# A state-space mixer between two transformer blocks: table work placed earlier, own tiles ahead of the states, the scan in two halves

### Which function is being tuned?

```python
x = x + 0.5 * ffn(layernorm(x))     # 2 layers: windowed attention (8 heads of 64, window 64), gated MLP
x = x + ssm(layernorm(x))           # the mixer
x = x + 0.5 * ffn(layernorm(x))
...
def ssm(h):
    x, z = split(in_proj(h))                          # 256 channels each
    x = silu(causal_conv4(x) + conv_b)
    dtA = exp(log_dt)[:, None] * (A_re + 1j * A_im)   # 256 channels x 16 states
    dB = (exp(dtA) - 1) / A
    K = 2 * real(einsum('hn,hnl->hl', C * dB, exp(dtA[:, :, None] * ell)))
    y = causal_convolution(x, K) + D_skip * x
    return out_proj(y * silu(z))
```

### Which lines change?

- `PIECE_OPS` places the 24 operations of `table_op` in steps 18 to 33: three in steps with k % 4 == 1, one in the others (before: steps 27 to 35, six of them in step 35). The pieces lie in other parts of the arena.
- The powers get three operations in the steps with an up projection (before none there), ahead of `gate_blocks`; `spread_powers` moves from step 22 to 14, `coefficients` from 23, 24 and 26 to 15, 16 and 17.
- The mixer's norms of chunks 0 and 1 (numbers 11 and 12) move from the head of the mixer into steps 32 and 33 of block 0, in banks 0 and 1, ahead of that step's up projection. The last inner norm is now number 13, the mixer's chunk 2 number 14.
- The mixer starts with the matmuls of the taps. The z projections of chunks 0 and 1 come ahead of the x projections, with four banks in turn.
- Own tiles 0 and 1 come ahead of the states, 2 and 3 among them, 4 and 5 behind them, in six banks; 6 and 7 among the far tiles. The ring of Toeplitz buffers has 11 (before 13).
- All copies of `vring` are on ScalarE (before every other one on VectorE). States go to two banks in turn.
- VectorE multiplies the states of each quarter by their coefficients and scans each half by itself.
- The rotary table and the projection weights of block 1 are loaded by layer, behind all far tiles.

```diff
-PIECES = ((0, 0), (0, 1), (0, 2), (1, 1), (1, 2), (0, 3), (1, 0), (1, 3))
-PIECE_OPS = {27: 2, 28: 2, 30: 2, 31: 2, 32: 4, 33: 3, 34: 3, 35: 6}
+PIECES = tuple((c, at) for c in range(2) for at in range(4))
+PIECE_OPS = {k: 3 if k % 4 == 1 else 1 for k in range(18, 34)}
...
-TRING = 13
+TRING = 11
-MIX_N = (11, 12, 13, 15)
+MIX_N = (11, 12, 14, 15)
+X_FIRST = 2
...
         def macaron_pe(pe, m):   # ups
-                pe.wait_ge(s_yn, inner_norm(m, c) + 1)
+                pe.wait_ge(s_yn, MIX_N[1] + 1 if m == 0 and c == LCHUNKS - 2 else inner_norm(m, c) + 1)
...
+                if m == 0 and k == 33:
+                    norm_var(pe, MIX_N[0], QB)
+                    norm_var(pe, MIX_N[1], KB)
                 if live(k - 4):
                     out_project(k - 4, k)
                 if live(k - 3):
                     context(k - 3, k)
+                if m == 0 and k == 32:
...
+                    norm_center(pe, MIX_N[0], QB, main(0))
+                    norm_center(pe, MIX_N[1], KB, main(1))
+                if m == 0 and k == 33:
+                    norm_spread(pe, MIX_N[0], QB)
+                    norm_spread(pe, MIX_N[1], KB)
...
         def macaron_dve(dve, m):
-                if ups_at(k) is not None:
-                    gate_blocks(dve, c0 + ups_at(k))
+                if m == 0 and k == 33:
+                    norm_scale(dve, MIX_N[0], QB, xcols(xa, 0))
+                    norm_scale(dve, MIX_N[1], KB, xcols(xa, 1))
                 if m == 0:
-                    for _ in range(0 if k < 3 or ups_at(k) is not None else 2 if k < 9 else 1):
+                    for _ in range(0 if k < 3 else 2 if k < 9 else 3 if ups_at(k) is not None else 1):
...
-                    if k == 22:
+                    if k == 14:
                         spread_powers(dve)
-                    elif k == 23:
-                        coefficients(dve, 0)
...
+                    elif 15 <= k <= 17:
+                        coefficients(dve, k - 15)
                     for _ in range(PIECE_OPS.get(k, 0)):
                         table_op(dve, piece)
                         piece += 1
+                if ups_at(k) is not None:
+                    gate_blocks(dve, c0 + ups_at(k))
...
         def mixer_pe(pe):
+            own_tile(0)
+            own_tile(1)
+            pe.wait_ge(s_fin, LCHUNKS)
+            v_transposes(0)
+            v_transposes(1)
+            pe.wait_ge(s_silu, 8)
+            for n in range(VUNITS):
+                if n + 2 < VUNITS:
+                    v_transposes(n + 2)
+                states(n)
+                if n < 4:
+                    project_in(12 + n)
+                elif n in (8, 12):
+                    pe.wait_ge(s_silu, 4 * CHUNKS)
+                    own_tile(n // 4)
+            pe.wait_ge(s_ve, VUNITS)
+            own_tile(4)
+            own_tile(5)
+            pe.wait_ge(s_ur, GR // GC)
+            for q in range(GR // 4):
+                far_tiles(q)
+                if 1 <= q < 3:
+                    own_tile(q + 5)
                 if q:
                     to_tokens(q - 1)
...
         def mixer_dve(dve):
+            for hf in range(2):
+                own_states(2 * hf)
+                own_states(2 * hf + 1)
+                scan(hf)
...
         def mixer_sync(sp):
             sp.wait_ge(s_kd, 64)
-            sp.wait_ge(s_pv, RUN)
+            sp.wait_ge(s_wo, RUN)
             for g in range(GR):
                 if g >= TRING:
                     sp.wait_ge(s_tg, g - TRING + 1)
-                elif g == 6:
-                    sp.wait_ge(s_e, len(PIECES))
                 elif g == 7:
                     sp.wait_ge(s_fin, LCHUNKS)
-                elif g == 11:
-                    sp.wait_ge(s_u, VUNITS)
```

More of the change, by code:

```diff
@@ L140, in build, with powers @@
         sqf = take(2, CHUNK)
[L142 to L145, removed]
+        ROT_AT, QKV_AT = XT_AT, XT_AT + DEPTH * T
+        HS_AT, SQ_AT = E_AT + 3 * GC * P, E_AT + 3 * GC * P + T
+        block_at = lambda at: arena[:, at:at + GC * P].rearrange("p (a b) -> p a b", a=GC)
+        e_t = [block_at(at) for at in (E_AT, E_AT + GC * P, E_AT + 2 * GC * P, ROT_AT, ROT_AT + GC * P, QKV_AT,
+                                       HS_AT, HS_AT + GC * P)]
+        def powers(c, g):
+            return e_t[4 * c + g // GC][:, g % GC, :]
+        vring = [arena[:, SQ_AT + i * CHUNK:SQ_AT + (i + 1) * CHUNK].rearrange("p (a b) -> p a b", a=4)
+                 for i in range(VRING)]
+        toep = [block_at(at) for at in (SQ_AT + 2 * GC * P, ROT_AT + T, ROT_AT + T + GC * P, QKV_AT + GC * P,
+                                        QKV_AT + 2 * GC * P, WT_AT, QKV_AT + 3 * GC * P,
+                                        XS_AT, XS_AT + GC * P, XS_AT + 2 * GC * P, XS_AT + 3 * GC * P)]
+        take = carver(V_AT, XS_AT)
         x_tok = take(DIN // 2, 4, TILES)
[L147 to L150, removed]
         xs = vk.rearrange("p (a b c) -> p a b c", a=2, b=TILES)
@@ L226, in build @@
         s_rotd = sem("s_rotd")
+        s_rotr = [sem(f"s_rotr{l}") for l in range(DEPTH)]
         s_init = sem("s_init")
@@ L290, in build @@
         s_vt = sem("s_vt")
[L291 to L292 removed]
+        s_ve = sem("s_ve")
         s_kk = sem("s_kk")
@@ L379, in inner_norm @@
         def inner_norm(m, c):
-            return NORMS * m + CHUNKS + c + (CHUNKS - 1 if m == 0 and c == LCHUNKS - 1 else 0)
+            return NORMS * m + CHUNKS + c + (2 if m == 0 and c == LCHUNKS - 1 else 0)
         def norm_at(m, k):
@@ L747, in gelus @@
                 gelu_blocks(act, c0 + c)
-                if m == 0 and c == 3:
+                if m == 0 and c == 1:
                     wf = w_t.rearrange("p c g t -> p c (g t)")
@@ L789, in rotate @@
                 t, s, l = t0 + i, i % TILES, i // TILES
-                if m == 0 and j == 0 and s == 0:
-                    dve.wait_ge(s_rotl[l], 1)
+                if j == 0 and s == 0:
+                    dve.wait_ge(s_rotr[l] if m else s_rotl[l], 16 if m else 1)
                 if j == 0 and t > 1:
@@ L881, in macaron_dve @@
                     row_max(k - 2)
+                if m == 0 and k == 33:
+                    norm_vare(dve, MIX_N[0], QB)
+                    norm_vare(dve, MIX_N[1], KB)
                 if live(k):
@@ L948, in macaron_pool @@
                     norm_pow(pool, norm_at(m, k)[0])
+                if m == 0 and k == 33:
+                    norm_pow(pool, MIX_N[0])
+                    norm_pow(pool, MIX_N[1])
                 if live(k):
@@ L1131, in table_op @@
             if op == 0:
[L1132 to L1137, removed]
+                if n in (3, 4):
+                    dve.wait_ge(s_rk, TILES)
+                    dve.wait_ge(s_rotd, 16)
+                elif n >= 5:
+                    dve.wait_ge(s_v, (TILES, TILES + 8, RUN)[n - 5])
                 dve.tensor_tensor(o4, left(0), right(c), ALU.mult)
@@ L1156, in rotary, with unit, unit_bank, x_bank @@
             last.then_inc(s_rotl[l], 1)
[L1159 to L1164, removed]
+        def unit(i):
+            if i < X_FIRST:
+                return i, 2
+            if i < X_FIRST + 2 * CHUNKS:
+                return divmod(i - X_FIRST, 2)
+            if i < 3 * CHUNKS:
+                return i - 2 * CHUNKS, 2
+            return i - 3 * CHUNKS, 3
+        def unit_bank(i):
+            return bank[(4, 5, 0, 1)[i % 4]] if i < X_FIRST + 2 * CHUNKS else bank[4 + i % 2]
+        def x_bank(j):
+            return (bank[3], bank[7])[j % 2]
         def v_unit(n):
@@ L1169, in v_unit, with project_in @@
             return b, c, half
+        OWN = [bank[i] for i in (2, 3, 4, 5, 6, 7)]
         def mixer_pe(pe):
             last_c = LCHUNKS - 1
[L1173 to L1194, removed]
-                    pe.wait_ge(s_yn, MIX_N[c] + 1)
-                if u > 1:
-                    pe.wait_ge(s_silu, u - 1)
-                bk = bank[4 + u % 2]
+            def project_in(i):
+                c, e = unit(i)
+                if i < X_FIRST or (i < X_FIRST + 2 * CHUNKS and e == 0):
+                    pe.wait_ge(s_yn, MIX_N[c] + 1)
+                if i >= X_FIRST + 2 * CHUNKS:
+                    pe.wait_ge(s_silu, i - 1)
+                elif i > 3:
+                    pe.wait_ge(s_silu, i - 3)
+                bk = unit_bank(i)
                 at = col(c)
@@ L1207, in project_in, with x_to_tokens @@
                 last.then_inc(s_in, 1)
[L1209 to L1215, removed]
-                last.then_inc(s_xt, 1)
[L1218 to L1227, removed]
+            def x_to_tokens(j):
+                c, e = divmod(j, 2)
+                pe.wait_ge(s_silu, X_FIRST + j + 1)
+                if j > 1:
+                    pe.wait_ge(s_xe, j - 1)
+                for i in range(4):
+                    last = pe.transpose(x_bank(j)[:, i * P:(i + 1) * P], xs[:, e, 4 * c + i, :], ident)
+                last.then_inc(s_xt, 1)
             pe.wait_ge(s_cb, 1)
```

(169 more changed lines are left out.)

90 lines of the change are left out of this document (32 added, 58 removed).

### What does the profiler show before the change?

How to read it: one execution, slowest core, us unless ns; L and a number is a source line. 1 busy time by engine, 2 the same in 40 slices (tenths; PEclk the granted TensorE clock), 3 DMA queues, 4 the chain that set the end, 5 groups by cost and what they waited for, 6 DMA issues and landing times. The chain is left out here.

```text
span 947.2 us, 22947 instructions
## 1 busy us (share of the span) xinstructions
PE 844.4 (89%) x8896; PEld 552.8 (58%) x8896; DVE 618.7 (65%) x1183; ACT 589.7 (62%) x1749; POOL 506.2 (53%) x239
## 2 busy tenths in 40 slices
PE   4799999999889897789996878999999999999866
PEld 2476666667465555455565634666667666665642
DVE  3689787978597979452053048787767667687621
ACT  1477878778767675423421205888778787878642
POOL 4988676767566663030000009986767586676400
PEclk9999999999999999779997989999999999999987
DMA  6133321212111111003629701211212112111100
GB/s 206 49 88 88 112 57 24 46 35 46 23 35 24 35 24 34 1 12 82 170 81 289 259 12 34 57 46 24 47 35 46 35 34 46 24 46 24 35 24 32
DMA packets 55551, 57.29 MB, mean 60 GB/s; under 512 B 5226, under 2 KB 40468, under 8 KB 55188
## 3 DMA queue, kind: packets, MB, share of 16 engines
q1 hardware_dynamic: 55444, 55.84, 22.6%
HBM read 27.25 MB, written 3.41 MB: 32 GB/s over the span
## 5 line engine op out<-in xcount | busy, mean ns | idle before, releaser
L922 POOL TENSOR_TENSOR arena<-arena 128x1024 f32<-128x1024 f32 x64 | 151.0, 2360 | 154.9 <-DVE arena L801 154.0
L929 POOL TENSOR_TENSOR rn<-smax,exp_half 128x16 f32<-128x16 f32 x64 | 186.9, 2920 | 22.2 <-DVE smax L840 19.4
L739 ACT ACTIVATE arena<-bank,mx 128x128 f32<-128x128 f32 x512 | 180.5, 402 | 2.3 <-DVE mx L810 2.2
L704 ACT ACTIVATE arena<-bank 128x512 f32<-128x512 f32 x128 | 77.0, 602 | 137.9 <-DVE arena L801 137.8
L365 POOL TENSOR_TENSOR rstd<-vare,exp_half 128x4 f32<-128x4 f32 x28 | 28.7, 1028 | 240.8 <-DVE vare L359 240.8
L937 POOL TENSOR_TENSOR arena<-arena,rn 128x1024 f32<-128x1024 f32 x64 | 128.4, 2006 | 5.0
L739 ACT ACTIVATION_READ_ACCUMULATOR arena<-bank,mx 128x1 f32 x512 | 124.7, 244 | 0.0
L799 DVE TENSOR_TENSOR arena<-bank,arena 128x512 f32<-128x512 f32 x128 | 87.4, 683 | 16.3 <-PE bank L472 15.4
L822 DVE TENSOR_TENSOR arena<-arena,rsum 128x512 f32<-128x512 f32 x128 | 96.5, 795 | 2.2
L810 DVE TENSOR_REDUCE mx<-bank 128x4 f32<-128x512 f32 x128 | 82.1, 683 | 23.4 <-PE bank L528 22.3
L413 PE MATMUL bank<-arena,w 128*128 128x512 f32 (+1 forms) x192 | 88.6, 610 | 0.8 <-DVE arena L376 0.8
(11 more groups left out here) (167 smaller groups left out, 1490.9 us busy)
## 6 DMA issues: line engine op xcount, KB each, us to landing
vk<-vk SPq DMA_DIRECT2D x128, 128.0 KB, 2.3
arena<-kpad SPq DMA_DIRECT2D x32, 512.0 KB, 7.3
arena<-xa SPq DMA_DIRECT2D x32, 128.0 KB, 2.4
arena<-xb SPq DMA_DIRECT2D x32, 128.0 KB, 2.3
arena<-in_wqkv SPq DMA_DIRECT2D x4, 768.0 KB, 4.9
rotd<-arena SPq DMA_DIRECT2D x1, 2048.0 KB, 8.5
arena<-rotd SPq DMA_DIRECT2D x1, 2048.0 KB, 9.0
x_main<-in_x SPq DMA_DIRECT2D x4, 256.0 KB, 3.8
```

Of the source, the lines that this page charges most:

```text
L704: act.activation(sq[t % 2][:, at:at + INNER], bk[:, :], ACT.Square).then_inc(s_to, 1)
L739: last = act.activation(prob[:, r, j, :], SC[r][:, j * P:(j + 1) * P], ACT.Exp, bias=mx[:, 4 * r + j:4 * r + j + 1], accum_out=esum[:, t % ...
L922: pool.tensor_tensor(t1[t % 2], t1[t % 2], t2[t % 2], ALU.add).then_inc(s_add, 1)
L929: pool.tensor_tensor(rn[:, :], smax[:, t % 2, :], exp_half[:, :], ALU.pow).then_inc(s_rn, 1)
```

### How long did it take before?

| what | before |
|---|---|
| median of 3 runs | 951.07 us (950.54 to 958.59) |
| the profiled execution, its time | 948.96 us |
| the profiled execution, its span | 947.2 us |
| PE busy | 844.4 us (89%) |
| VectorE (DVE) busy | 618.7 us (65%) |
| ScalarE (ACT) busy | 589.7 us (62%) |
| GpSimd (POOL) busy | 506.2 us (53%) |
| mean granted clock of TensorE (PE) | 0.959 |

### Did it help?

Faster: a run takes 2.9% less time than it did.

The changed kernel took 923.23 us (median of 4 runs, 921.67 to 930.89) beside 950.81 us of the kernel before (950.36 to 958.59): a ratio of 0.971, 95% interval 0.963 to 0.978. Timed once more it took 925.32 us (918.05 to 931.31) beside 950.62 us, ratio 0.973 (0.966 to 0.980). The profiled execution of the changed kernel took 922.57 us, its span is 920.8 us.

A forecast was written before the change was run, and what follows sets the result against it. A chain of single waits was taken to set the pace at the end of block 0 and in the mixer; 30 us gained less 4 added gave 26 us, so 925 us, range 911 to 940.

The forecast's parts named there:

- The end of block 0: Tail of block 0: nine table operations and two norms leave it, up projection starts near 415 instead of 428.2, about 12 us.
- The steps of block 0: Steps 18 to 33: twelve table operations one to a step, twelve in VectorE's gelu wait; the loop should hardly change.
- 3 us lost to the norms: Step 33 of block 0: the two norms moved there hold up its up projection by some 3 us.
- The rival of the forecast: Steps 18 to 33: VectorE sets the pace, adding 29 us against 26 gained, 954 us or more; slower by over 1%: 0.04.
- The mixer behind the last up projection: Mixer: scan covered by states and tiles, 10 us; late-transfer waits, 2 to 3 us, and some 5 us of low clock go.
- the scan's wait: Mixer: first half of scan under the states, six own and four far tiles cover the second; 10 us gained.
- late transfers: Mixer: early own tiles release Toeplitz buffers sooner, so waits for late transfers, 2 to 3 us, go.
- low clock: Mixer, 500 to 540 us: some 5 us of low clock go as Toeplitz buffers are released earlier.
- Block 1: Block 1, after the mixer: the prediction names no gain and no cost there.

### Why the time was forecast right, and which of its terms were not

The forecast was 925 us (911 to 940) and the time is 923.2 us. The direction held, and so did the main idea that late table work and waits in the mixer held TensorE up. That the total came within 2 us is luck: the end of block 0 and its steps gave about 14 us more than forecast, the mixer and block 1 about 13 to 17 less. The main cause of the gain is the table work's earlier place: with its late step list put back alone, the changed kernel took 942.2 us instead of 923.2, and its trace shows 19 to 20 us of it, 7 to 8 up to the up projection of step 33 and 11.6 between that and the last one. (By the ratios to the kernel before, 0.983 beside 0.971, it is about 12 us.)

- *The end of block 0, forecast: 12 us.* The stretch from the up projection of step 33 to the last one fell from 44.8 to 26.1 us, by 18.7. Nine table operations of 1.22 us (11 us) had stood ahead of the last norms and the taps. In the kernel with the late list, TensorE stood idle 8.7 us until the last of them ended, and ran the taps at little more than half the speed behind that idle time (6.55 us for 3.68, granted clock 0.55). The forecast counted the wait and left this second effect out; before the change the granted clock was 0.84 and 0.78 in this stretch, after it 1.00. The norms add to it: put back at the head of the mixer, they made this stretch 8.6 us longer and the steps before it 3 to 4 us shorter, so by the traces moving them is worth 4 to 5 us net; the times alone do not show it (ratio 0.971 with and without).
- *The steps of block 0, forecast: no change for the table work, 3 us lost to the norms.* They became 4 to 5 us shorter although the norms cost the 3 to 4. The forecast counted operations: as many stood in steps without an up projection before as after. These traces show that it matters how many stand in one step. With one in a step and three ahead of the gates, the four steps from 25 to 29 take 43.6 us, beside 42.4 to 42.7 in block 1 of the kernel before, which has no table work: some 7 us of operations cost about 1. With two in each of steps 27 and 28 the same four steps took 48.1 us, in the changed kernel with the late list; 1.4 us of the 4.5 more are waits of TensorE, and 3.0 us are longer busy time at a granted clock of 0.93 instead of 1.00. The rival of the forecast, that VectorE paces the steps and each operation counts in full, does not hold for the changed kernel. With two to a step it does: 4.9 us of operations cost 5 to 6.
- *The mixer behind the last up projection, forecast: 17 to 18 us, from the scan's wait (10), late transfers (2 to 3) and low clock (5).* This is the step that failed: 6.0 us came. The two waits did go: before, TensorE waited 10.3 us for the scan and 2.4 for loads, after for neither. What the forecast put at nothing is what the loads cost where they now run, beside the states and own tiles: TensorE waits 8.0 us there that have no releaser (before: 0.9). With the loads beyond the ring left out, 1.5 are left and the stretch takes 100.3 us, 14.5 less than before the change. The 5 us for the clock did not come as a net gain either: TensorE's time outside its waits is 100.2 us before and 100.3 after. The granted clock rose from 0.94 to 0.98 in the mean of the stretch, but work moved in: two x projections of 3.6 us each stood ahead of the last up projection before and stand behind it now, and the taps (3.7 us) and two z projections (2 us) went the other way. The early own tiles pay by starting the loads 20 us earlier: with own tiles 0 to 5 all behind the states there was no wait for the scan either, but 13.1 us of waits for loads, and the stretch took 121.0 us, more than the 114.8 before the change. So the scan's wait and the loads lay over one another, and taking the scan's wait away alone would have bought little.
- *Block 1, forecast: unchanged.* From the output's transposes to the end the trace of after is 5.5 us longer, the repeat 1.8. Of the 5.5, 3.3 us lie between the first query projection of block 1 and its first up projection, 88.1 us for 84.8, at a granted clock of 0.91 where it was 0.96. The five other traces with this block 1 take 86.7 to 86.8 us there, at 0.94. TensorE waits no longer there than before (10.0 us after, 10.8 before), so the later loads of weights and rotary tables are not waited for. Why the clock is lower stays open. So does the worth of scanning in two halves: with the first half's scan moved behind all states, the two runs that can be compared took 931.5 and 932.4 us beside 925.3, and the intervals overlap.

The waits without a releaser sit at fixed places. Between those at 462.8, 472.7, 482.7 and 488.2 us lie 254, 255 and 128 matmuls, each with its weight load, so about 256 instructions or twice that. The profile's two instruction queues (packets, MB, share of the DMA engines):

```profile
q8 instruction: 71, 1.16, 0.5%
q14 instruction: 37, 0.30, 0.1%
```

A packet of the first is 16.3 KB, and both together move 1.46 MB for 22,990 instructions, 64 bytes each: 256 instructions are one packet. The 71 packets would hold 18,176 instructions, and TensorE ran 17,792 matmuls and weight loads, so this queue is taken to be TensorE's. Its packets are timed in the trace. The five waits that end at 462.83, 472.71, 482.73, 488.21 and 493.41 us each end 1.4 to 1.6 us after one of them has been moved (at 461.34, 471.25, 481.28, 486.61 and 491.91 us). A sixth, 0.5 us ahead of the first own tile, follows no packet and stands without the loads too. In the repeat six waits end 1.4 to 1.7 us after a packet, and without the loads the two that are left (0.5 us each) end 1.4 us after one. So TensorE waits for its next block of instructions, which comes late while the DMA engines are busy (share 0.84 between 446 and 478 us): the block is shown by these times, the part of the traffic by leaving the loads out. The packets themselves took no longer beside the loads (0.9 to 1.2 us in this stretch) than without them (0.9 to 1.4), so they began late; what held them back is not shown. The Trainium skill, in "Runtime: NRT & Kernel Launch", section "Instruction fetch mechanics", says that instructions are refilled in blocks of 16 KiB (256 instructions) by a DMA queue of the sequencer's own, and that the cost of crossing a boundary is mostly hidden. The spacing here agrees; beside busy DMA engines the cost does not: up to 2.7 us at one boundary, beside 0.5 without the loads.

### What carries over to other kernels?

Spread side work of an engine one operation to a step, and put what is more than that where the engine waits anyway: 24 operations placed so cost a few us, placed late in bunches 12 to 19 us more. Before two waits that follow one another are added up, ask what went on during the first: here the transfers advanced while TensorE waited for the scan, and with the scan covered but the loads late the mixer's stretch took 121.0 us, beside 114.8 before the change. Transfers that can start earlier need their buffers released earlier, and that is a matter of the order of the consumer's work. Count a price for what they then run beside: here 8.0 us of waits.

### What was not expected of the hardware?

TensorE, in an unbroken run of short matmuls (about 30 ns each), stopped for 0.3 to 2.7 us about every 128 or 256 matmuls while the DMA engines were busy, and went on 1.4 to 1.6 us after a packet of its instruction queue; with the traffic left out the stops were 0.5 us. And "issue" in the waits means only that the profile finds no releaser: an 8.7 us wait for VectorE's last table operation stood under the same name as these stops.
